# Summing the attention slots of 14 tiles in PSUM while they are turned

## The edit

For the first 14 tiles VectorE stops after the weighting (L958): it adds nothing and writes no `ctx_sb`. In place of the two transposes of `ctx_sb`, TensorE does two chains of f32 matmuls, one for each half of 128 columns: the weights are a slot's weighted values, the moving operand is the identity, and PSUM accumulates over the c + 1 slots, so that the sum arrives turned. Because TensorE now reads the ring, a gather into slots that such a tile held waits for its turn (`attT_ps`) as well.

```diff
--- before.py
+++ after.py
@@ -88,6 +88,8 @@
     FLAG_STEP = 20
 
     FF_STEP = 7
+
+    PE_SUMS = range(14)
 
     CASTS = (4,) * 4 + (3, 2, 3, 3, 2, 3, 2, 3, 3)
     FLAG_UNIT = 7
@@ -526,7 +528,9 @@
             def gather(n):
                 s, u, c = sorted_at[n], ring_at[n], cap[n]
                 pool.wait_ge(rec_made, group_of[n] + 1)
-                wait(pool, ctx_ready, max(ring_after[n], n - GB) + 1)
+                room = max(ring_after[n], n - GB)
+                wait(pool, ctx_ready, room + 1)
+                wait(pool, attT_ps, max((m + 1 for m in PE_SUMS if m <= room), default=0))
                 wait(pool, x_kept, max(ring_after[n], n - GB) + 1)
                 pool.indirect_dma_start(ring[:, u:u + 2, :].rearrange("p u n -> p (u n)"), None, rec_dram,
                                         bass.IndirectOffsetOnAxis(rec[:, s, S:S + 1], 0),
@@ -955,7 +959,11 @@
                 link(nc.vector.tensor_reduce(den[:, :], w.rearrange("p c h -> p h c"), AX.X, ALU.add))
                 link(nc.vector.reciprocal(den[:, :], den[:, :]))
                 link(nc.vector.tensor_tensor(w, w, den[:, :].unsqueeze(1).to_broadcast([P, c + 1, H]), ALU.mult))
-                link(nc.vector.tensor_tensor(by_head, by_head, w.unsqueeze(3).to_broadcast([P, c + 1, H, DK]), ALU.mult))
+                weighted = nc.vector.tensor_tensor(by_head, by_head, w.unsqueeze(3).to_broadcast([P, c + 1, H, DK]), ALU.mult)
+                if n in PE_SUMS:
+                    weighted.then_inc(ctx_ready, 1)
+                    return
+                link(weighted)
                 left = c + 1
                 while left > 2:
                     half = left // 2
@@ -1186,9 +1194,15 @@
             def turn_ctx(n):
                 pe.wait_ge(ctx_ready, n + 1)
                 wait(pe, h_ready, n - 1)
+                u, c = ring_at[n], cap[n]
                 for k in range(KD):
-                    ins = nc.tensor.transpose(bank[6 + n % 2][:, k * P:(k + 1) * P], ctx_sb[n % 2][:, k * P:(k + 1) * P],
-                                              ident[:, :])
+                    turned_ctx = bank[6 + n % 2][:, k * P:(k + 1) * P]
+                    if n in PE_SUMS:
+                        for i in range(c + 1):
+                            ins = nc.tensor.matmul(turned_ctx, ring[:, u + 1 + i, D + k * P:D + (k + 1) * P], ident[:, :],
+                                                   start=i == 0, stop=i == c)
+                    else:
+                        ins = nc.tensor.transpose(turned_ctx, ctx_sb[n % 2][:, k * P:(k + 1) * P], ident[:, :])
                 ins.then_inc(attT_ps, 1)
 
             def project_ctx(n):
```

## The program it belongs to

```python
mask = adj.astype(jnp.float32) + jnp.eye(n, dtype=jnp.float32)
q = (h @ Wq.T + bq).reshape(n, N_HEADS, D_K)
k = (h @ Wk.T + bk).reshape(n, N_HEADS, D_K)
v = (h @ Wv.T + bv).reshape(n, N_HEADS, D_K)
scores = jnp.einsum('nhd,mhd->hnm', q, k) / jnp.sqrt(jnp.float32(D_K))
scores = jnp.where(mask[None, :, :] == 0, jnp.float32(-1000000000.0), scores)
attn = jax.nn.softmax(scores, axis=-1)
ctx = jnp.einsum('hnm,mhd->nhd', attn, v).reshape(n, D_MODEL)
attn_out = ctx @ Wo.T + bo
h1 = _layer_norm(h + attn_out, ln1_g, ln1_b)
ff = jax.nn.relu(h1 @ W1.T + b1) @ W2.T + b2
h2 = _layer_norm(h1 + ff, ln2_g, ln2_b)
```

## Baseline

| | |
|---|---|
| time, median of 3 runs | 681.51 us (680.24 to 684.38) |
| the profiled execution: time, span | 682.82 us, 681.0 us |
| mean granted TensorE clock | 0.885 of full speed |
| TensorE matmul busy | 514.9 us (76%) |
| VectorE busy | 480.3 us (71%) |
| ScalarE busy | 319.8 us (47%) |
| GpSimd busy | 333.0 us (49%) |
| chain that ended last, by engine | VectorE 44%, TensorE 38%, issue 7%, GpSimd 4%, DMA 2%, ScalarE 2% |

### Profiler output for the unedited kernel

The page is one execution under the profiler, slowest core; times in us unless marked ns, Lnnn a source line. Parts: engine busy times, 40 slices in busy tenths (PEclk is TensorE's granted clock), DMA queues, the critical chain, the costliest instruction groups (busy, mean ns, idle before and its releaser), DMA issues.

```text
span 681.0 us, 8271 instructions
## 1 busy us (share of the span) xinstructions
PE 514.9 (76%) x2353; PEld 392.7 (58%) x2353; DVE 480.3 (71%) x1149; ACT 319.8 (47%) x673; POOL 333.0 (49%) x342
## 2 busy tenths in 40 slices
PE   2899999353455467878598797998999577999990
PEld 1565565242333355657486576776877455777880
DVE  7454666745878898898977999799855799960121
ACT  1534244236364254656474343564554534555641
POOL 6100000047650446885377087888888888621113
PEclk9899999787777687878798798998999788999995
DMA  8999999999999566778375034546553344300001
GB/s 232 355 406 404 372 404 401 371 318 418 409 418 378 226 224 266 265 235 288 143 270 163 9 117 115 155 128 180 153 166 97 108 144 125 94 23 16 17 16 48
DMA packets 55968, 147.76 MB, mean 217 GB/s; under 512 B 14781, under 2 KB 29885, under 8 KB 47729
## 3 DMA queue, kind: packets, MB, share of 16 engines
q1 hardware_dynamic: 36016, 92.05, 36.1%
q0 software_dynamic: 19904, 55.16, 25.3%
HBM read 141.32 MB, written 20.97 MB: 238 GB/s over the span
## 4 chain that ended last, share of the span: by engine, by line
DVE 44%; PE 38%; issue 7%; POOL 4%; DMA 2%; ACT 2%; POOLq 1%; DVEq 0%; ACTq 0%
PE bank L1231 9%; PE bank L1134 7%; PE bank L1218 6%; PE bank L1116 6%; DVE ring L958 6%; DVE score L939 5%; DVE ring L938 5%; DVE ring L962 4%; POOL ring L535 3%; PE bank L1118 3%; DMA ring<-rec_scratch,rec 2%; DVE words_left L788 2%; DVE ring L763 2%; PE bank L1198 2%; DVE words L792 2%
## 5 line engine op out<-in xcount | busy, mean ns | idle before, releaser
L535 POOL DMA_INDIRECT ring<-rec_scratch,rec x172 | 221.3, 1287 | 52.4 <-issue 52.4
L590 ACT ACTIVATE adj_b_sb<-adj_i_sb 128x2048 bf16<-128x2048 int32 x64 | 121.8, 1905 | 112.6 <-DMA adj_i_sb<-in_adj 98.3
L1218 PE MATMUL bank<-h1T,w_sb 128*128 128x256 f32 x512 | 123.8, 394 | 9.6 <-ACT uT L664 9.6
L1231 PE MATMUL bank<-w_sb,uT 128*128 128x256 f32 x512 | 126.0, 402 | 3.2 <-ACT uT L664 3.1
L531 POOL DMA_INDIRECT ring<-rec_scratch,rec x32 | 42.2, 1320 | 156.8 <-issue 145.2
L1218 PEld LDWEIGHTS bank<-h1T,w_sb 128*128 128x128 f32 x512 | 99.4, 199 | 27.3 <-issue 13.8
L1231 PEld LDWEIGHTS bank<-w_sb,uT 128*128 128x128 f32 x512 | 101.4, 203 | 20.1 <-ACT uT L664 5.5
L1134 PE MATMUL bank<-adj_b_sb,bit_diag 128*128 128x256 bf16 x512 | 80.3, 322 | 14.1 <-DVE adj_b_sb L779 14.1
L664 ACT ACTIVATE uT<-bank,b_sb 128x256 f32<-128x256 f32 x128 | 58.0, 474 | 69.1 <-PE bank L1218 69.1
L1134 PEld LDWEIGHTS bank<-adj_b_sb,bit_diag 128*128 128x128 bf16 x512 | 59.1, 116 | 31.5 <-issue 13.4
L1116 PE MATMUL bank<-early,ring 128*128 128x512 f32 x128 | 63.0, 616 | 18.0 <-DMA early<-in_bv 12.4
(11 more groups left out here) (135 smaller groups left out, 703.5 us busy)
## 6 DMA issues: line engine op xcount, KB each, us to landing
adj_i_sb<-in_adj SPq DMA_DIRECT2D x64, 1024.0 KB, 8.6
rec_scratch<-y_sb SPq DMA_DIRECT2D x12, 384.0 KB, 9.2
ring<-in_xT SPq DMA_DIRECT2D x32, 128.0 KB, 7.8
rec_scratch<-uT SPq DMA_DIRECT2D x10, 384.0 KB, 9.7
rec_scratch<-ring SPq DMA_DIRECT2D x10, 384.0 KB, 9.7
ring<-rec_scratch,rec POOLq DMA_INDIRECT x204, 4.7
rec_scratch<-in_x SPq DMA_DIRECT2D x8, 384.0 KB, 9.0
rec_scratch<-in_x SPq DMA_DIRECT2D x2, 512.0 KB, 10.9
```

The costliest lines, as they stand in the source:

```text
L535: pool.indirect_dma_start(ring[:, u + 2 + i, :], None, kv_rows, bass.IndirectOffsetOnAxis(rec[:, s, i:i + 1], 0), bounds_check=2 * N - 1, ...
L590: nc.scalar.activation(adj_b_sb[:, i % BB, :], adj_i_sb[:, i % AB, :], ACT.Square, accum_out=row_sum[:, t, half:half + 1]).then_inc(adj_ca ...
L1218: ins = nc.tensor.matmul(ff1_ps_at(u, f), w1_sb[:, k, f * P:(f + 1) * P], h1T[:, k, :], start=k == 0, stop=k == KD - 1)
L1231: nc.tensor.matmul(ff2_bank(u, i)[:, 0:D], uT[:, f, i * P:(i + 1) * P], w2_sb[:, f, :], start=f == 0, stop=False)
```

## Forecast, written ahead of the run

VectorE was taken to set the pace from the first tile's scores, TensorE close behind. Early steps (0 to 7 us) and the tile of 16 neighbours (2 to 9), against gains of 2 or 3, were taken as +5 us: 686 us, range 672 to 701.

## Measured

Slower: a run takes 0.58% more time than it did.

The changed kernel took 684.89 us (median of 20 runs, 682.75 to 688.6), the kernel before 680.25 us in as many runs beside it (679.33 to 684.38): a ratio of 1.0058, 95% interval 1.0042 to 1.0074, so 2.9 to 5.0 us slower.

The account below looks back on a forecast made before the run.

Parts of the forecast that it names:

- Forecast 686 us, within 1%: Whole kernel: 686 us, with chances 0.41 for within 1%, 0.20 for faster and 0.39 for slower by over 1%.
- VectorE gives up 25 us: First 14 tiles: the 69 additions of 256 columns in 39 instructions that go are worth 25 us of VectorE.
- TensorE gets 37 to 72 us, less about 10 for the transposes: First 14 tiles: 166 f32 matmuls replace 28 transposes, 0.22 us each at the upper clock level, twice that lower.
- Early steps: 0 to 7 us longer: Chain from additions through turn into packing: a tile of four neighbours gets 0 to 2 us longer, over four steps.
- a general remark that the clock should rise in part: TensorE: being busier should raise its clock in part; no size given.
- The tile of 16 neighbours: 2 to 9 us: At that tile: 34 matmuls against 5.1 us of additions make the path 2 to 9 us longer.
- Steps that only VectorE limits gain 2 or 3 us: Some steps where VectorE alone is the limit: they get 2 or 3 us shorter.
- its slower rival: Between 260 and 320 us TensorE, busy 86%, becomes the limit; most of some 20 added us stays: 700 us.
- Gathers start later: Ring slots come free only after the turn, which delays a few gathers; no size given.

## Review

### Why the prediction was right in its sum and wrong in two of its terms

The main cause: the sum of the slots stands in the chain of waits on either engine, and TensorE is the dearer of the two. With the additions left out on both engines (only the row's own slot was turned), the kernel took 664.02 us, 16.5 us less than the kernel before (interval 11.6 to 21.3); with the additions kept on VectorE and the matmuls done as well, it took 702.47 us, 20.8 us more (15.9 to 25.7). The change, which does both, measured +0.58%, or 4.0 us (2.9 to 5.0). That the difference of the two, 4.3 us, comes so close is luck: each is known to 5 us only, and from the scores of tile 7 to those of tile 14 the one kernel was 8.1 us shorter and the other 15.2 us longer, 7.1 us together, where the changed kernel was 3.6 us longer. What the change took from VectorE came back as waits for TensorE: VectorE was busy 23.5 us less and waited 24.7 us more between 150 and 420 us, 23.4 of them for TensorE.

The forecast sum was right, and so was the mechanism, dearer matmuls in the chain. That 686 us came so close is partly luck as well: two terms that were too large made up for losses that had no term.

- *Forecast 686 us, within 1%.* Measured 684.89 us against 680.25, ratio 1.0058 (1.0042 to 1.0074).
- *VectorE gives up 25 us.* Its busy time fell by 23.5 us. About two thirds of the additions (16.5 of 25 us) were on the path; with nobody adding, VectorE waited 7.43 us for the rows of the tile of 16 neighbours, against 1.91 before, so part of the rest was lost there.
- *TensorE gets 37 to 72 us, less about 10 for the transposes.* The accumulating turns were busy 48.6 us for 332 records, and 28 transposes at the old mean (15.1 us for 64) were 6.6 us: 42 us more, in the middle of what was forecast. The rest of TensorE became faster, as the next point shows.
- *Early steps: 0 to 7 us longer.* This term was too large, as no lengthening was measured. With TensorE summing tiles 0 to 6 alone the kernel took 681.05 us, ratio 1.0003 (0.9981 to 1.0024). The forecast step weighed the turn against the additions and left its effect on the packing to a general remark that the clock should rise in part, without a price. At tile 2 the turn did grow by 2.3 us over additions and transposes, but the packing right behind it shrank by 2.5 us: its two halves of 16 matmuls took 3.41 and 2.59 us before and 1.88 and 1.75 us after. All packing together was busy 80.3 us before, 66.2 us in the changed kernel, 76.7 us with nobody adding and 65.6 us with both engines adding, so it was the matmuls that brought the clock up. The Trainium skill, "TensorE: Matmul & The Clock Gate", section "What's actually happening", says that the array's gate rests at half rate and that activity releases it; the trace agrees, with 3.41 and 1.75 us for the same 16 matmuls.
- *The tile of 16 neighbours: 2 to 9 us.* This term came out too large. Its turn took 9.49 us, as sized, but with this tile given back to VectorE the kernel still took 684.08 us (1.0037, 1.0011 to 1.0064), some 1.4 us less, with intervals that overlap. VectorE waited 10.91 us for this tile's projection, and when it did the additions itself the projection came only 1.2 us sooner, counted from the first scores.
- *Steps that only VectorE limits gain 2 or 3 us.* Such a gain is there up to tile 8, whose scores start 3.7 us earlier than before, counted from the first scores (single traces, which scatter by 1 to 2 us); at tile 9, the one of 16 neighbours, only 0.8 us of it is left. The loss comes in the next steps: 2.7 us ahead at tile 10, the changed kernel is 3.5 us behind at tile 13. With TensorE summing tiles 7 to 13 alone the kernel took 683.02 us, 1.0035 (1.0013 to 1.0057), and its trace loses the same 6.1 us between these two tiles; with TensorE summing tiles 0 to 6 alone nothing is lost there. The prediction's sum had no term for the turns of the other tiles in this stretch; its slower rival, in which most of some 20 us would have stayed on the path, had.
- *Gathers start later.* The prediction gave this no price, and none is shown: with the wait alone added to the kernel before, the kernel took 682.96 us, 1.0029 (0.9993 to 1.0064), which leaves room for anything from none to all of the 4.0 us. Between 150 and 420 us GpSimd waited 31.1 us for turns, yet VectorE's wait for gathered rows was 9.4 us in sum before and 9.2 after. But at the tile of 16 neighbours it grew from 1.91 to 3.16 us: the gathers into its slots can start only when tile 5, which held them, has been turned and ScalarE has copied its rows' features out of them, so being ahead with tiles 6 to 8 does not bring them forward.

That last wait in the changed kernel's chain (start us, us, engine, tile, line), from tile 5's turn over the landing of the last row to the scores of the tile of 16 neighbours:

```profile
254.98 2.51 PE bank L1202 x20
...
283.19 2.86 DMA ring<-rec_scratch,rec
286.07 4.70 DVE ring L942
```

The changed kernel's timeline at the tile of 16 neighbours shows how a longer turn reaches the other engines (start us, us, engine, line, operation, operands, count, idle before and releaser). First TensorE, then ScalarE, then VectorE:

```profile
322.58 9.49 PE L1202 MATMUL bank<-ident,ring 128*128 128x128 f32 x68 [2.10 <-DVE ring L962]
...
337.57 1.10 PE L1232 MATMUL bank<-h1T,w_sb 128*128 128x256 f32 x4 [1.05 <-ACT uT L668]
338.60 0.69 PE L1210 MATMUL bank<-bo_sb,ones_row 1*128 1x256 f32 x2
```

```profile
332.11 0.38 ACT L615 ACTIVATE attT<-bank 128x256 f32<-128x256 f32 x1 [9.45 <-PE bank L1202]
...
333.18 1.90 ACT L594 ACTIVATE adj_b_sb<-adj_i_sb 128x2048 bf16<-128x2048 int32 x1
...
335.08 1.90 ACT L594 ACTIVATE adj_b_sb<-adj_i_sb 128x2048 bf16<-128x2048 int32 x1
...
336.97 1.18 ACT L668 ACTIVATE uT<-bank,b_sb 128x256 f32<-128x256 f32 x3
```

```profile
340.39 0.42 DVE L982 SCALAR_TENSOR_TENSOR early<-bank,early 128x256 f32<-128x256 f32 x1 [10.91 <-PE bank L1212]
```

ScalarE, which takes its work in order, sits 9.45 us in front of the copy out of PSUM. Only then come the two casts, and only then the activations (L668) for the feed-forward, for which TensorE now waits 1.05 us itself. The projection (L1210) stands behind that, and VectorE's 10.91 us of waiting behind the projection. In the next step the turn of tile 10, ten matmuls, stands in a stretch in which the chain runs through TensorE alone. Its turn and VectorE's wait for the list behind it, first in the kernel before, then in the changed one:

```profile
345.53 0.38 PE L1190 MATMUL bank<-ident,ctx 128*128 128x128 f32 x2
347.81 0.77 DVE L785 MAX8 words<-bank 128x8 f32<-128x256 f32 x2 [2.46 <-PE bank L1138]
```

```profile
343.65 2.39 PE L1202 MATMUL bank<-ident,ring 128*128 128x128 f32 x20
347.94 0.76 DVE L789 MAX8 words<-bank 128x8 f32<-128x256 f32 x2 [4.47 <-PE bank L1146]
```

The turn is 2.0 us longer and so is the wait. It is 4.45 to 4.47 us in all three kernels in which TensorE sums this tile in VectorE's place, and 2.42 us with TensorE summing tiles 0 to 6 alone.

Where the feed-forward has begun, TensorE has little idle time of its own in which to hide the sums: between 260 and 363 us it was busy 95.7 of 103 us (85.1 before). It has more while only lists are made (62.8 of 110 us between 150 and 260 us, 49.9 before), and there the same amount of work costs less: the turns of tiles 0 to 6 took 24.5 us and those of tiles 7 to 13 24.1 us, but with additions and matmuls both done the stage from tile 0 to tile 7 grew by 6.4 us and the one from tile 7 to 14 by 15.2 us.

TensorE became busier (514.9 to 534.8 us) and the kernel slower. The Trainium skill, "Perfetto Trace Analysis", section "Optimization Strategies", names a matmul engine that is used as highly as possible as the general goal; in this case it brought no gain, as the added matmuls replaced cheaper additions.

### What to carry to other kernels

Weigh a move of work from one engine to another by the difference of the two prices at the place in the chain where it stands, not by the idle share of the receiving engine: here it was 25 us of additions against 42 us of matmuls, both largely in the chain. Price the two halves of such a move apart, once with the work taken from the giver and once with it added to the receiver; here the two measured ratios (0.976 and 1.031) show that a result near 1 hides two large effects, though their sum is only a rough check. Count what the receiver's added work does to its own next instructions: here a faster packing paid for the whole of it at tile 2. And follow a gain to the next wait: 3.7 us won up to tile 8 were down to 0.8 at tile 9, whose gathers came no sooner.

### What the runs showed of the hardware that was not expected

Between 260 and 363 us the granted clock rose from 0.88 to 0.97 with the accumulating matmuls in place of transposes, and to 0.91 with neither additions nor matmuls; the packing was busy 14 us less over the kernel (80.3 to 66.2 us). Within one tile, in the kernel that adds on both engines, the same f32 matmuls went at 0.32 us in the first half of a turn, behind 7.34 us of waiting for VectorE, and at 0.22 us in the second. The stage ahead of the first scores, which is alike in all eight kernels up to there, took 151.7 to 155.1 us in their profiled executions, nearly as much scatter as the effect that was looked for; two single traces could not have shown it.
